# Four graph-attention layers in one kernel: filler matmuls, the order of GpSimd's roots, the split of the low parts, and a PE-masked start of the GAT exponents

### What is the reference?

```python
def reference(x, adj, ...):                      # x (8, 1024, 128) f32, adj (1024, 1024), symmetric, about 0.8% ones
    h = relu(layernorm(x)); x = x + L0(h)
    h = relu(layernorm(x)); x = x + L1(h)
    h = relu(layernorm(x)); x = x + L2(h)
    h = relu(layernorm(x)); x = x + L3(h)
    return x

L0:  e = (h Ws)(h Wt)^T;  softmax(where(adj > 0, e, -9e15)) @ (h Wc)
L1:  4 heads of 32: softmax(where(adj, Q K^T / sqrt(32), -inf)) @ V, then @ Wo^T + bo
L2:  h = x * node_weights + node_bias + x;  h = layernorm(h W) * gamma + beta
     s1, s2 = h a1, h a2;  e = leaky_relu(s1[:, None] + s2[None, :], 0.2)
     elu(softmax(where(adj > 0, e, -9e15)) @ h + h)
L3:  Wh = h W;  s1, s2 = Wh a1, Wh a2;  e = leaky_relu(s1[:, None] + s2[None, :], 0.2)
     softmax(where(adj > 0, e, -9e15)) @ Wh
```

### What was edited?

- In front of layer 1 and in it there are more WARM products, ("QK", 1, 0, 1) goes from the start phase to step 5 beside its low part, three S1 items of the second head come ahead of the steps, and S1_LEAD goes from 2.0 to -2.5. A new item FILL puts 16 matmuls of 128 columns that add to an unread corner of a bank in front of ("M", 1, 1).
- POOL's inverse root for layer 2's first norm is walked at step 8 of the second half (item ROOT) and not at step 6 (LN), and the second root at step 12 and not 11. LN and LN2 stay where they were on DVE; SV and SB of layer 2 move by a step or none.
- The low parts of layer 1 on DVE are steps 21, 22, 24, 25, 26, 28 to 31 and not 24 to 31; all others are POOL's.
- In the GAT layers the second half's maximum reduction starts from the first half's result, and writes to PSUM; the separate maximum of the two goes.
- For the first two exponents of each GAT layer PE lays mask and shift into one work bank (CM), and DVE writes the masked exponent from it at once (ZF), without ZM. The masks of steps 7 of both layers go from DVE to POOL.

```diff
...
 S1_RATE = 2.5
-S1_LEAD = 2.0
+S1_LEAD = -2.5
 WARM_UP = 56
...
 DVE_LOW0 = (0, 2, 3, 5, 6)
-ALL_DVE1 = 24
+DVE_LOW1 = (21, 22, 24, 25, 26, 28, 29, 30, 31)
 AW = 2 * (DH + 1)
 ACT_ROWS = ((2, 0),)
-DVE_MASK = ((2, 7), (3, 7), (3, 10), (3, 13), (3, 15))
+DVE_MASK = ((3, 10), (3, 13), (3, 15))
 S1_ROW0, S1_ROW1 = DK, 3 * DH
...
-L2_BEFORE = ((4, ("OT", 0)), (5, ("WO", 0)), (6, ("LN", 2, 0)), (8, ("NR", 2, 0)), (9, ("T", 2, 0)),
-             (10, ("V", 2, 0), ("SC", 2, 0)), (11, ("LN2", 0)), (15, ("SV", 2, 0)), (16, ("SB", 2, 0)))
+L2_BEFORE = ((4, ("OT", 0)), (5, ("WO", 0)), (6, ("LN", 2, 0)), (8, ("ROOT", 2, 0), ("NR", 2, 0)),
+             (9, ("T", 2, 0)), (10, ("V", 2, 0), ("SC", 2, 0)), (11, ("LN2", 0)), (12, ("ROOT2", 0)),
+             (16, ("SV", 2, 0)), (17, ("SB", 2, 0)))
...
-    put(("QK", 1, 1, 0), ("QK", 1, 0, 0), ("LN", 1, 1), ("QL", 1, 1, 0), ("QL", 1, 0, 0), ("V", 1, 0), ("WARM", 6, 4))
-    put(("NR", 1, 1), ("T", 1, 1), ("BIAS", 0), *s1(1, 0, 0, 0), ("QK", 1, 1, 1), *s1(1, 0, 1, 0), *s1(1, 0, 2, 0))
-    put(*s1(1, 0, 3, 0), ("V", 1, 1), *s1(1, 0, 0, 1), *s1(1, 0, 1, 1), ("QK", 1, 0, 1), *s1(1, 0, 2, 1), *s1(1, 0, 3, 1))
-    put(("WARM", 5, 3), ("M", 1, 0), ("WARM", 3, 3), ("QL", 1, 1, 1), ("VL", 1, 0), ("VL", 1, 1))
+    put(("QK", 1, 1, 0), ("QK", 1, 0, 0), ("LN", 1, 1), ("QL", 1, 1, 0), ("QL", 1, 0, 0), ("V", 1, 0), ("WARM", 9, 4))
+    put(("NR", 1, 1), ("T", 1, 1), ("BIAS", 0), *s1(1, 0, 0, 0), ("WARM", 2, 4), ("QK", 1, 1, 1), *s1(1, 0, 1, 0))
+    put(*s1(1, 0, 2, 0), *s1(1, 0, 3, 0), ("V", 1, 1), *s1(1, 0, 0, 1), *s1(1, 0, 1, 1), ("WARM", 3, 3), *s1(1, 0, 2, 1))
+    put(*s1(1, 0, 3, 1), ("WARM", 5, 3), ("M", 1, 0), ("QL", 1, 1, 1), ("VL", 1, 0), ("VL", 1, 1))
+    put(*s1(1, 1, 0, 0), *s1(1, 1, 1, 0), *s1(1, 1, 2, 0))
     put(("SHIFT",), ("BIAS", 1))
...
-    waiting = [x for kh in range(2) for t in range(HT) for x in s1(1, 1, t, kh)]
+    waiting = [x for kh in range(2) for t in range(HT) for x in s1(1, 1, t, kh)][3:]
     for u in range(2, 2 * HEADS):
...
         beside[half + later] += items
-    beside[0] += [("QL", 1, 0, 1)]
+    beside[5] += [("QK", 1, 0, 1), ("QL", 1, 0, 1)]
     owed = S1_LEAD
...
             if item[0] == "M":
-                rows.append(item)
+                rows += [("FILL", 16), item] if item == ("M", 1, 1) else [item]
             else:
...
             put(("SC", 2, 1), ("SA", 2, 0), ("V2", 0), ("LN2", 1), *g[1][0][2:], ("WARM", 12), ("SV", 2, 1), ("SB", 2, 1))
-            put(("WARM", 8), ("N2", 1), *g[0][1], ("V2", 1), ("C", 2, 0), ("CB", 2, 0))
+            put(("WARM", 13), ("N2", 1), *g[0][1], ("V2", 1), ("C", 2, 0), ("CM", 2, 0), ("CB", 2, 0))
         else:
-            put(("SC", 3, 0), ("SV", 3, 0), ("SB", 3, 0), ("ELU", 1), ("LN", 3, 1), ("V", 3, 0), ("WARM", 8))
+            put(("SC", 3, 0), ("WARM", 6), ("SV", 3, 0), ("SB", 3, 0), ("ELU", 1), ("LN", 3, 1), ("V", 3, 0), ("WARM", 5))
             put(("NR", 3, 1), ("T", 3, 1), ("WARM", 2), *g[0][0], ("SC", 3, 1), ("SV", 3, 1), g[1][0][0])
-            put(("SB", 3, 1), *g[0][1], ("V", 3, 1), ("SA", 3, 0), ("C", 3, 0), ("CB", 3, 0), *g[1][0][1:3])
+            put(("SB", 3, 1), *g[0][1], ("V", 3, 1), ("SA", 3, 0), ("WARM", 5), ("C", 3, 0), ("CM", 3, 0), ("CB", 3, 0))
         steps = 2 * T
         beside = {s: [] for s in range(steps + LAG)}
-        beside[0] += [("SA", layer, 1)] + ([("G", 3, 1, 3, 0)] if layer == 3 else [])
+        beside[0] += [("CM", layer, 1), ("SA", layer, 1)] + (g[1][0][1:] if layer == 3 else [])
         for t in range(HT):
...
             if s < steps:
-                put(("Z", layer, s), ("ZM", layer, s), ("EXP", layer, s))
+                put(*([("ZF", layer, s)] if s < 2 else [("Z", layer, s), ("ZM", layer, s)]), ("EXP", layer, s))
             if s >= LAG:
...
-ON_WORK_BANKS = ("FOLD", "T", "QK", "V", "TURN", "S1", "M", "OT", "WO", "SB", "SA", "SC", "FOLD2")
+ON_WORK_BANKS = ("FOLD", "T", "QK", "V", "TURN", "S1", "M", "OT", "WO", "SB", "SA", "SC", "FOLD2", "CM")
 WORK = [item for item in SCHEDULE if item[0] in ON_WORK_BANKS]
...
 HELD_BANK = {("QK", 0, 1, 0): 3, ("QK", 0, 1, 1): 4, ("T", 1, 0): 5, ("T", 1, 1): 3, ("QK", 1, 1, 1): 4, ("V", 1, 0): 6,
-             ("V", 1, 1): 5, ("QK", 1, 0, 1): 7, ("V", 0, 0): 5, ("QK", 0, 0, 1): 6,
+             ("V", 1, 1): 5, ("V", 0, 0): 5, ("QK", 0, 0, 1): 6,
              ("SB", 2, 0): 4, ("SB", 2, 1): 7, ("SB", 3, 0): 4, ("SB", 3, 1): 7}
...
         return slice(0, HALF) if (s % 8 in DVE_LOW0 or s == 2 * T - 1) == vector else None
-    return slice(0, 2 * HALF) if (s >= ALL_DVE1) == vector else None
+    return slice(0, 2 * HALF) if (s in DVE_LOW1) == vector else None
...
         s2_fall = sb("s2_fall", [P, T])
-        g_max = sb("g_max", [P, T, 2])
-        g_both, fall = sb("g_both", [P, 2, HT]), sb("fall", [P, 2, HT])
+        g_half, fall = sb("g_half", [P, T]), sb("fall", [P, 2, HT])
         c_col = sb("c_col", [P, 2, HT], F16)
...
         g_done, c_s, c_ready, cb_full, d_ready = sem("g_done"), sem("c_s"), sem("c_ready"), sem("cb_full"), sem("d_ready")
-        z_done, zm_dve, zm_pool, p_done = sem("z_done"), sem("zm_dve"), sem("zm_pool"), sem("p_done")
+        z_done, zf_done, zm_dve, zm_pool, p_done = sem("z_done"), sem("zf_done"), sem("zm_dve"), sem("zm_pool"), sem("p_done")
         hp_s, pos_s, neg_s, elu_ready = sem("hp_s"), sem("pos_s"), sem("neg_s"), sem("elu_ready")
...
                 eng.wait_ge(sc_read, nth(kind, *at))
+            elif kind == "CM":
+                eng.wait_ge(zf_done, nth("ZF", *at))
             elif kind == "FOLD":
...
         def wait_masked(eng, layer, s):
-            eng.wait_ge(zm_dve if (layer, s) in DVE_MASK else zm_pool, nth_masked(layer, s))
+            if s < 2:
+                eng.wait_ge(zf_done, nth("ZF", layer, s))
+            else:
+                eng.wait_ge(zm_dve if (layer, s) in DVE_MASK else zm_pool, nth_masked(layer, s))
...
                     pe.wait_ge(o_ready, u)
-                if s == 0:
-                    pe.wait_ge(qk_ready, nth("QL", 1, 0, 1))
                 at, width = place(1, s, PLACES), AW
...
                 if hf == 0 and layer == 3:
-                    pe.wait_ge(z_done, 2 * T)
+                    pe.wait_ge(z_done, nth("Z", 2, 2 * T - 1))
                 pe.wait_ge(sv_ready, nth("SV", layer, hf))
...
                                      start=(n == 0), stop=(n == HT - 1), skip_group_check=True)
+                last.then_inc(wk_full, 1)
+
+            def masked_shifts(layer, s):
+
+                bk = take("CM", layer, s)
+                pe.matmul(bk, ident_b[:], mask_t[:, s, cols_of(0)], start=True, stop=False, skip_group_check=True)
+                pe.wait_ge(c_ready, nth("C", layer, 0))
+                for n in range(HT):
+                    last = pe.matmul(bk[:, tile_cols(n)], c_col[:, 0, n:n + 1].to_broadcast([P, P]), ident_h[:],
+                                     start=False, stop=(n == HT - 1), skip_group_check=True)
                 last.then_inc(wk_full, 1)
...
                     pe.matmul(bank[:, at], ident_b[:], mask_a[:, 0, 0:HALF], start=True, stop=True)
+
+            def keep_busy(products):
+
+                for _ in range(products):
+                    pe.matmul(bank[:, ACC1_BANK, HALF - P:], ident_b[:], mask_a[:, 0, 0:P], start=False, stop=False,
+                              skip_group_check=True)
...
                     spread_c(*at)
+                elif kind == "CM":
+                    masked_shifts(*at)
                 elif kind == "WARM":
                     keep_warm(*at)
+                elif kind == "FILL":
+                    keep_busy(*at)
...
+            def g_max(hf):
+                return bank[:, S2_BANK + 1 if hf else ACC_BANK + 1, 0:HT]
+
             def neighbour_maxima(layer, hf, t, kh):
...
                     dve.wait_ge(g_done, n - 2)
-                dve.tensor_tensor_reduce(junk_g[:, n % 2], bk, mask_a[:, hf * HT + t, cols_of(kh)],
-                                         1.0, -3.0e38, ALU.add, ALU.max, g_max[:, hf * HT + t, kh:kh + 1])\
-                    .then_inc(g_done, 1)
+                half = g_half[:, hf * HT + t:hf * HT + t + 1]
+                if kh == 0:
+                    least, dst = -3.0e38, half
+                else:
+                    dve.wait_ge(g_done, nth("G", layer, hf, HT - 1 if hf else t, 0))
+                    least, dst = half, g_max(hf)[:, t:t + 1]
+                dve.tensor_tensor_reduce(junk_g[:, n % 2], bk, mask_a[:, hf * HT + t, cols_of(kh)], 1.0, least,
+                                         ALU.add, ALU.max, dst).then_inc(g_done, 1)
...
                 last_g = nth("G", layer, hf, HT - 1, 1)
-                done = 2 * (nth("C", layer, hf) - 1)
                 dve.wait_ge(g_done, last_g)
-                s1 = s_col[:, tiles_of(hf), 0:1]
-                both = g_max[:, tiles_of(hf)]
-                dve.tensor_tensor(g_both[:, hf].unsqueeze(2), both[:, :, 0:1], both[:, :, 1:2], ALU.max).then_inc(c_s, 1)
```

(32 more changed lines are left out.)

### What does the profiler show before the change?

The page is one execution under the profiler, slowest core; times in us unless marked ns, Lnnn a source line. Parts: engine busy times, 40 slices in busy tenths (PEclk is TensorE's granted clock), DMA queues, the critical chain, the costliest instruction groups (busy, mean ns, idle before and its releaser), DMA issues.

```text
span 246.5 us, 4889 instructions; the slowest of 8 cores (236.5 to 246.5 us)
## 1 busy us (share of the span) xinstructions
PE 205.2 (83%) x1690; PEld 134.3 (54%) x1690; DVE 182.8 (74%) x531; ACT 104.0 (42%) x153; POOL 118.6 (48%) x113
## 2 busy tenths in 40 slices
PE   6778899998998899999989597899479687839683
PEld 6434667673422334645556374556279574638572
DVE  2799984775558445889884559877898939799992
ACT  2264655432114233655555527041264644335540
POOL 5660113506206544989883905036596762047450
PEclk9999999998559555999999779799958997988998
DMA  5998000001102210000000000000000000000011
GB/s 119 257 332 211 2 3 3 0 3 33 32 19 53 56 48 23 3 0 3 4 0 3 0 3 0 0 3 1 0 3 0 0 0 5 0 0 0 3 44 43
DMA packets 8472, 8.06 MB, mean 33 GB/s; under 512 B 2048, under 2 KB 7424, under 8 KB 8448
## 3 DMA queue, kind: packets, MB, share of 16 engines
q1 hardware_dynamic: 8448, 7.75, 11.4%
HBM read 5.65 MB, written 0.52 MB: 25 GB/s over the span
## 4 chain that ended last, share of the span: by engine, by line
PE 47%; DVE 18%; issue 15%; POOL 14%; ACT 2%; DMA 2%; POOLq 1%; DVEq 0%; SPq 0%
POOL adj_sb L1334 11%; PE bank L549 5%; PE bank L589 5%; PE bank L742 4%; DVE junk L1081 4%; PE bank L590 4%; PE bank L509 3%; PE bank L631 3%; PE bank L520 3%; DVE p_lo L1087 2%; DMA x_sb<-in_x 2%; PE bank L731 2%; PE bank L498 2%; PE bank L557 2%; PE bank L608 2%
## 5 line engine op out<-in xcount | busy, mean ns | idle before, releaser
L1296 POOL TENSOR_TENSOR p_lo<-p 128x1024 f16<-128x1024 f32 (+1 forms) x29 | 51.6, 1788 | 48.2 <-ACT p L838 48.0
L838 ACT ACTIVATE p<-bank 128x1024 f32<-128x1024 f32 (+1 forms) x48 | 42.3, 882 | 45.0 <-PE bank L590 31.8
L731 PE MATMUL bank<-v,adj_sb 128*128 128x129 f32 x256 | 36.9, 304 | 11.0 <-ACT adj_sb L856 9.0
L1334 POOL TENSOR_TENSOR adj_sb<-adj_sb,mask_t 128x512 f32<-128x512 f32 x27 | 31.2, 1173 | 21.9 <-DVE adj_sb L1178 21.3
L731 PEld LDWEIGHTS bank<-v,adj_sb 128*128 128x128 f32 x256 | 34.3, 216 | 13.3 <-issue 6.4
L1081 DVE CUSTOM_DVE_ANT_0 junk<-bank,mask_a 128x512 bf16<-128x512 f32 x40 | 26.2, 688 | 14.2 <-PE bank L549 13.5
L1081 DVE CUSTOM_DVE_ANT_0 junk<-bank,mask_a,mx_half 128x512 bf16<-128x512 f32 x40 | 28.4, 748 | 9.4 <-PE bank L549 8.2
L856 ACT ACTIVATE adj_sb<-adj_sb,s_col 128x512 f32<-128x512 f32 x32 | 22.6, 720 | 28.2 <-POOL adj_sb L1334 27.7
L589 PE MATMUL bank<-mask_t,ident_b 128*128 128x512 bf16 x64 | 27.4, 428 | 0.0
L590 PE MATMUL bank<-st_q,st_k 97*128 97x512 f16 x64 | 27.2, 425 | 0.0
L631 PEld LDWEIGHTS bank<-v,p 128*128 128x128 bf16 x256 | 18.2, 105 | 12.2 <-issue 9.9
(11 more groups left out here) (150 smaller groups left out, 371.1 us busy)
## 6 DMA issues: line engine op xcount, KB each, us to landing
adj_sb<-in_adj SPq DMA_DIRECT2D x8, 512.0 KB, 10.3
x_sb<-in_x SPq DMA_DIRECT2D x2, 256.0 KB, 4.0
st_k<-high SPq DMA_DIRECT2D x16, 32.0 KB, 1.8
st_q<-high SPq DMA_DIRECT2D x16, 32.0 KB, 1.8
out<-x_sb SPq DMA_DIRECT2D x2, 256.0 KB, 2.3
w_v<-in_v SPq DMA_DIRECT2D x4, 64.0 KB, 7.1
st_k<-low SPq DMA_DIRECT2D x8, 32.0 KB, 1.9
st_q<-low SPq DMA_DIRECT2D x8, 32.0 KB, 1.8
```

The lines of the kernel that those rows point to most:

```text
L731: last = pe.matmul(bank[:, bk, col:col + VW], p_gat[:, s % 4, tile_cols(n)], values[:, kt], start=first, stop=(kt == T - 1), skip_group_ch ...
L838: act.activation(p32[:, at, 0:width], flat, ACT.Exp, scale=scale).then_inc(exp_done, 1)
L1296: pool.tensor_tensor(p_lo[:, at, cols], p32[:, at, cols], p_hi[:, at, cols], ALU.subtract)\
L1334: pool.tensor_tensor(zm[:, s % 4], z[:, s % 4], mask_t[:, kt, cols_of(hf)], ALU.add).then_inc(zm_pool, 1)
```

### What were the times without the change?

| | us |
|---|---|
| time, median of 3 runs | 244.88 |
| lowest and highest | 244.65, 247.99 |
| the profiled execution's own time | 248.28 |
| its span on the slowest core (core 2) | 246.5 |
| spans of the 8 cores | 236.5 to 246.5 |
| PE busy | 205.2 (83%) |
| DVE busy | 182.8 (74%) |
| POOL busy | 118.6 (48%) |
| ACT busy | 104.0 (42%) |

### What did the forecast say?

The slowest core was taken to be bound by its clock, with PE the limit in layer 1's first steps. The terms 2.5 + 1.5 + 1.4 = 5.4 us gave 239.5 us, range 234.0 to 244.5 us.

### Faster or slower?

New time over old: 0.944, so faster.

| | before | after |
|---|---|---|
| time, median, us | 245.74 | 232.57 |
| lowest and highest, us | 244.65 to 247.99 | 231.91 to 233.10 |
| spans of the 8 cores, profiled execution, us | 236.5 to 246.5 | 227.2 to 231.1 |
| mean granted clock of the cores | 0.885 to 0.935 | 0.969 to 0.991 |

The ratio is 0.944 (95% interval 0.932 to 0.956): 13.2 us, 5.4% of the medians, are gone. The forecast was 239.5 us.

A forecast was written before the change was run, and what follows sets the result against it.

The forecast's parts named there:

- the first term of the sum: First steps of layer 1: filler and S1 work where PE idles before the clock falls, counted at 2.5 us.
- The ceiling of 8 us: Slowest core, 80 to 100 us: 19.3 busy us at clocks 0.53 and 0.62; about 8 us to win at most.
- The 10 us between the slowest core and core 3: Same program: slowest core spans 246.5 us at mean clock 0.885, core 3 236.5 us at 0.930; the clock was blamed.
- chance which cores fall: Which cores fall is close to chance, and the time is that of the worst of eight; 2.5 us counted.
- The second term: End of layer 1: POOL's roots behind the low parts, low parts shared out from step 21; 1.5 us, not the whole 2.3.
- The third term: GAT layers: shift operations three to two, about 0.4 us per layer; masks about 0.3 us per layer; 1.4 us for both.
- The way to lose: Filler and delayed S1 lengthen a stage PE fills while a core still falls: first term loses some 4 us, time 246 us.

### Why was the prediction wrong: the clock was worth four times what I counted?

**The main cause.** The kernel became 13.2 us faster mainly because TensorE no longer falls to half clock in the first part of layer 1. Between 55 and 100 us the granted clock was 0.66 on the slowest core before (30.6 us at 1.2 GHz) and 0.85 on the best (13.5 us); it is 1.00 on all eight after. The time to the 9th exponent of layer 1 shows it: 100.9 us on core 5 before and 86.8 after, 14.1 us less, on a core whose whole span shrank by 14.2 us (what later stages win and lose cancels; the next sixteen steps alone give 3.5 us back, as the new order puts work there).

Two parts of the change hold the clock up, and each was taken back alone:

- Without the eight products of filler at the entry of layer 1 the kernel took 236.0 us, 3.5 us more. PE then waits 0.7 us for the normalised rows and 0.5 us for their rectified transposes, near 58 to 60 us, and three of the eight cores go to half clock at 60 to 65 us, the others not. Those three reach the 9th exponent of layer 1 at 91.7, 90.0 and 87.6 us, the five others, with the same program, at 86.3 to 86.6 us: that difference is the clock's. In the kernel before both waits stand in the timeline of PE, with what the clock does right behind them on the slowest core (start, us, engine, line, op, tiles, idle before and who ended it):

```profile
58.03 1.10 PE L498 MATMUL bank<-ident_f,hn 128*128 128x128 f32 x4 [0.66 <-DVE hn L947]
...
59.91 1.92 PE L509 MATMUL bank<-h_t,w_k 128*128 128x512 f32 x2 [0.46 <-ACT h_t L802]
```

On core 3, which did not fall there, the same two products of L509 took 1.10 us and not 1.92.

- With the order of before (lead of the maxima's scores, second query product in the entry, and without the 16 products in front of the second head's maxima) the kernel took 239.0 us, 6.4 us more (6.0 by three of its four executions), and all eight cores went to half clock at 72 to 77 us. There PE waits for the maxima. The longest of these waits stands in the kernel before too, on core 3, which goes to half clock right behind it (with the order put back, two of the eight fell at 72 us, before it):

```profile
73.93 0.59 PE L557 MATMUL bank<-ident_h,mx 128*1 128x128 f16 x4 [1.05 <-DVE mx L1081]
```

```profile
core 3: us, PE busy (x) PEld busy (x) DVE busy (x) ACT busy (x) POOL busy (x), PEclk, DMA share, GB/s
74.00:88.00 14.00, 14.00 (x81) 5.20 (x81) 5.79 (x18) 4.25 (x5) 6.64 (x4) 0.51 0.19 50
```

**Is it the clock, or the order itself?** With the old lead, but 31 small filler products in its waits and the query product later, the kernel took 232.1 us, as with the new lead. Without those fillers it took 236.6 us in the median (233.7 at best), and its cores fell again, for 3 to 20 us each. The new lead without its own filler took 232.1 us too. So the lead as such is worth nothing: on core 3 it trades 3.8 us won up to the 9th exponent for 3.0 lost in the next sixteen, against the old lead with filler, and 1.4 of the 3.8 us are clock (a core that kept its clock with the old lead needed 1.4 us less). Either way of keeping PE supplied gives the same time. A product that nobody reads does none of the kernel's work, so what it gives back is read as the clock's. The Trainium skill, TensorE: Matmul & The Clock Gate, section "What's actually happening", says "the default state is throttled, and activity releases the throttle". By that rule, a filler product can pay where PE would wait. Two of the runs agree, with 3.5 us for the entry and 2.5 to 4.5 us for the old lead's waits; the 16 products in front of the second head's maxima, in the new order, paid nothing.

**The step that failed** was the size of the first term of the sum, what a clock that stays up in layer 1 is worth. The prediction had named this mechanism, and put it at 2.5 us of at most 8; the two parts, each taken back alone, measured 3.5 + 6.4 = 9.9 us (9.5 with the 6.0 from above). Two mistakes made it small:

- The ceiling of 8 us held only what stood between 80 and 100 us: 19.3 busy us at 0.53 and 0.62 would be 11.1 at full clock, 8.2 less. The same core had been at half clock before, for 13.7 us between 60 and 75 us, and this was left out (window below). The 10 us between the slowest core and core 3, which the prediction held beside it, hid this: core 3 was itself at half clock for 13.5 us, only later, between 74 and 88 us. Its 9th exponent came at 92.1 us, against 86.5 on the same core after. The right yardstick was full clock, not the best core.

```profile
core 2: us, PE busy (x) PEld busy (x) DVE busy (x) ACT busy (x) POOL busy (x), PEclk, DMA share, GB/s
60.00:75.00 15.00, 15.00 (x38) 4.97 (x38) 6.98 (x20) 2.92 (x5) 3.22 (x3) 0.54 0.12 31
```

- I called it chance which cores fall, and so took only a third. Which core falls at the first place is indeed close to chance: in the profiled execution without the entry filler three of eight did. But before, every core fell somewhere, and a change that removes the wait removes the fall on all of them. As the time is that of the slowest of eight, the loss was paid in every execution (without the entry filler the lowest mean clock of a core was 0.942 to 0.951 in all four, in the changed kernel 0.968 to 0.973) and the gain comes whole.

**The second term**, POOL's root and gate ahead of a low part and the low parts shared out anew at the end of layer 1, was put at 1.5 us. With these taken back the kernel took 235.1 us, 2.5 us more. The price was not root and gate alone (2.3 us before): PE waited 2.9 us on core 3 for the first of two low parts that stood behind them in POOL's queue and took 5.79 us together. The last eight exponents of layer 1 took 16.0 us there and 12.3 in the changed kernel; about 0.4 us of the difference is the clock, as the one core that kept it took 15.6 us.

**The third term**, 1.4 us for the GAT layers, came out at 1.6 us (234.1 us with that structure taken back), though its parts were sized wrongly. I took the 1.28 us at "fall" for three small operations. It was one of them, and the wait for GpSimd in it. After the change the two operations that are left take 0.16 us each (the DVE timeline of core 5, the first with POOL's product beside it):

```profile
161.13 1.26 POOL L1365 TENSOR_TENSOR v<-scaled,w_beta 128x512 f32<-128x512 f32 x1
161.23 0.16 DVE L1192 SCALAR_TENSOR_TENSOR fall<-s_col,bank 128x4 f32<-128x4 f32 x1
161.43 0.16 DVE L1195 SCALAR_TENSOR_TENSOR c_col<-bank,fall 128x4 f16<-128x4 f32 x1
```

Before, the three took 1.67 us in layer 2 on the slowest core (0.16, 1.27, 0.16 and the gaps; on core 5 1.50 us, with 1.11 us for the third), now the two take 0.36 us: 1.1 to 1.3 us saved where 0.4 was counted. In layer 3, where POOL does nothing beside them, it is 0.2 us. The masked start in turn gives 0.4 us back in layer 2's steps, which take 21.9 us and not 21.5. It wins 1.2 us first: from the end of the shift's last operation to the first exponent it takes 1.4 us on core 5, where it took 2.6 before. Over all, the first exponent of layer 2 comes 24.9 us behind layer 1's last and not 27.0 (means of the cores, with the new structure and without).

**The way to lose** that I had named, filler lengthening a full stage while a core still falls, did not happen: no core falls there, and although PE is busy 9.99 of 10 us between 50 and 60 us, the first exponent of layer 1 comes at 67.8 to 68.5 us, against 68.0 to 68.3 on the cores that kept their clock without that filler.

The four parts taken back alone sum to 3.5 + 6.4 + 2.5 + 1.6 = 14.0 us (13.6 with 6.0) against 13.2 measured, so they overlap little. The 13 filler products that the change adds in the GAT layers were not taken back. What stays open: why the same waits on the same program let one core fall at once, another later and a third not at all; no run varied the moment of the waits alone. Nor was the move of the query product timed with all else as after: with the old lead and no filler, moving it later was worth 2.4 to 4.0 us, and how much of this is the clock is not shown.

### What carries over to other kernels?

Read the granted clock over the stretch for every core, and turn it into microseconds at half clock; price a removal against full clock, not against the best core, which may have fallen elsewhere. Where a PE-bound stage follows a few waits of half a microsecond, products that nobody reads, sized to the waits, can give back about twice their own time (here 8 of 0.22 us gave 3.5 us), and an order without the waits does the same; filler on top of such an order adds nothing. In a kernel timed by the slowest of eight cores, a fall that hits each core in three cases of eight is paid in nearly every execution (an estimate, if cores fall independently: 1 - (5/8)^8 = 0.98).

### What did the runs show of the hardware that I had not expected?

- Waits of 0.66 and 0.46 us, in a stretch in which PE was otherwise busy, came just before the clock was halved for 10 to 14 us on five of eight cores before; with eight products more of about 0.22 us (nine of them take 2.11 us and six 1.46) it was halved there on none, nor on any core in the six other runs that kept these eight.
- A DVE operation of 128x4 took 1.27 us with both inputs in SBUF, beside a POOL tensor_tensor of 1.26 us, and 0.16 us with one input in PSUM beside the same POOL operation. The kernel before, core 2:

```profile
175.25 1.26 POOL L1325 TENSOR_TENSOR v<-scaled,w_beta 128x512 f32<-128x512 f32 x1
175.26 1.27 DVE L1164 SCALAR_TENSOR_TENSOR fall<-s_col,g_both 128x4 f32<-128x4 f32 x1
```

The Trainium skill, SBUF — State Buffer, section "Who interferes with whom", says that a DVE instruction with two SBUF inputs contends with a GpSimd instruction that reads SBUF, and one with at most one SBUF input, outside its 2-port modes, does not. These traces agree, with 1.27 against 0.16 us. Read this way, writing the maxima to PSUM was worth more in layer 2 (about 1.1 us) than dropping the operation that joined them (about 0.2 us); no run took one of the two back alone.
